# Wide gate products, no opening matmuls, and a new order of decay loads and joins in a decoder kernel

### Which function is being tuned?

```python
h = layernorm(x)
mixed = causal_conv4(h @ qkv_w.T)          # q, k, v: 8 heads of 128
bb, aa = h @ b_w.T, h @ a_w.T              # 8 + 8 gate columns per token
beta = sigmoid(bb)
g = -exp(A_log) * softplus(aa + dt_bias)
alpha = exp(g)
def step(S, inp):                          # per sequence and head
    S = S * alpha_t
    kv = k_t @ S
    S = S + outer(k_t, (v_t - kv) * beta_t)
    return S, q_t @ S
out = (rms(o) * norm_w * silu(z)) @ out_w.T
```

### What was edited?

It has four parts. (1) The 16 opening matmuls on the identity are dropped. The gates are computed with the 16 weight columns stationary and 448 tokens moving; ScalarE copies the 16x448 result to SBUF, and four transposes bring each group back to tokens as rows; VectorE then reads the gates group by group. (2) In the opening, TensorE's and VectorE's work of unit 0 is interleaved with the gates, and ScalarE's filter of unit 0 stands ahead of the softplus. (3) In SyncE's queue the decay load of unit 6 comes after the exchange of head 0 instead of before it, the load of unit 7 after unit 4's diagonal blocks instead of within that exchange, and GpSimd's part 0 of head 0's join comes after the mask of unit 5 instead of unit 6. (4) In the last eight units the rows 7 and 8 of the last head's inversion, its transposed copy and its exchange stand one unit later, and part 1 of the join stands at the start of a unit instead of at the end of the one before.

```diff
--- before.py
+++ after.py
@@ -50,7 +50,7 @@
 SIGNALS = """
 w_first kq_w0 kq_w1 vz_w0 vz_w1 w_moe w_x1 w_ffn x_in0 x_in1 x_in2 x_in3 c_ident c_ba c_gdn setup_dve setup_act setup_pool out_done hidden_w0 hidden_w1
 ln ln_rstd xn lnT lnT_act lnT_dve
-ba ba_in soft_plus gates
+ba ba_sb ba_t ba_in soft_plus gates
 zeros proj_kq tap_kq conv_kq proj_vz tap_v conv_v cum_ps cum_w cum_in0 cum_in1 logs kk tanh sz gamma gam kq N0 QG vtok W0
 nd_w0 nd_w1 ni_in c_in tri td_w pair_in pair off_w dn_in0 dn_in1 M_ps M R_ps R Y1 A Y2 less Y3 R_sum O squares o_var o_rstd On oT gated out gdn_x
 ctx0 ctx1 ctx_sum mask_in0 mask_in1 k_bias
@@ -152,6 +152,7 @@
     k.On = k.xn[:, 0:2, :].rearrange("p a b -> p (a b)")
     k.gate_rows = k.small[:, 0:8, :].rearrange("p a b -> p (a b)").rearrange("p (n h s) -> p n h s", n=2, h=HEADS)
     k.cum_rows = k.silu[:, :, :].rearrange("p a b -> p (a b)")[:, 2 * GT - T:2 * GT]
+    k.gate_cols = [k.big_b[0:16, n, :] for n in (3, 5)]
     k.gamma = k.big_a[0:T, 1, :]
     k.gam = [p3(k.big_a[0:T, n, :]) for n in (2, 3)]
     k.qT, k.kT = ([k.big_b[:, n, :] for n in pair] for pair in ((0, 6), (1, 4)))
@@ -320,7 +321,8 @@
     return (5, 0) if g % 2 else (3, 4)
 
 
-GATE_BANK = 6
+def gate_bank(g):
+    return (6, 7, 3, 4)[g]
 
 
 def start_dve_stats(dve, k, s, g):
@@ -353,10 +355,13 @@
 def start_dve_gate_in(dve, k, s):
     (y, t1, t2, bb), _, _, _, _ = start_tiles(k)
     dve.wait_ge(s["c_ba"], 48)
-    dve.wait_ge(s["ba"], NG)
-    ba = k.ps[0:T, GATE_BANK, 0:2 * ALL].rearrange("p (s c) -> p s c", s=B)
-    dve.tensor_tensor(y, ba[:, :, HEADS:], k.dt_bias[:, :].unsqueeze(1).to_broadcast([T, B, HEADS]), ALU.add)
-    dve.tensor_copy(bb, ba[:, :, 0:HEADS]).then_inc(s["ba_in"], 1)
+    for g in range(NG):
+        dve.wait_ge(s["ba_t"], g + 1)
+        ba = k.ps[0:T, gate_bank(g), GT:GT + G * 16].rearrange("p (g c) -> p g c", g=G)
+        at = slice(G * g, G * g + G)
+        dve.tensor_tensor(y[:, at, :], ba[:, :, HEADS:], k.dt_bias[:, :].unsqueeze(1).to_broadcast([T, G, HEADS]), ALU.add)
+        ins = dve.tensor_copy(bb[:, at, :], ba[:, :, 0:HEADS])
+    ins.then_inc(s["ba_in"], 1)
 
 
 def start_dve_gate_out(dve, k, s):
@@ -419,12 +424,17 @@
         pe.wait_ge(s["c_ba"], 48)
     pe.wait_ge(s["lnT_act"], g + 1)
     pe.wait_ge(s["lnT_dve"], g + 1)
+    for c in range(KD):
+        ins = pe.matmul(k.ps[0:16, gate_bank(g), 0:GT], k.ba_w[:, c, :], k.gdn_xT[:, g, c, :], start=(c == 0), stop=(c == KD - 1))
+    ins.then_inc(s["ba"], 1)
+
+
+def start_pe_tokens(pe, k, s, g):
+
+    pe.wait_ge(s["ba_sb"], g + 1)
     for j in range(G):
-        at = (G * g + j) * 2 * HEADS
-        for c in range(KD):
-            ins = pe.matmul(k.ps[0:T, GATE_BANK, at:at + 2 * HEADS], k.gdn_xT[:, g, c, j * T:(j + 1) * T], k.ba_w[:, c, :],
-                            start=(c == 0), stop=(c == KD - 1))
-    ins.then_inc(s["ba"], 1)
+        ins = pe.transpose(k.ps[0:T, gate_bank(g), GT + j * 16:GT + (j + 1) * 16], k.gate_cols[g % 2][:, PER_SEQ[j]], k.ident[0:16, 0:16])
+    ins.then_inc(s["ba_t"], 1)
 
 
 def start_act_copy(act, k, s, g):
@@ -432,6 +442,13 @@
     for c, done in enumerate(("lnT_act", "lnT_dve")):
         act.wait_ge(s["lnT"], nth(g, KD, c))
         act.activation(k.gdn_xT[:, g, c, :], k.ps[:, turn_banks(g)[c], 0:GT], ACT.Copy).then_inc(s[done], 1)
+
+
+def start_act_gates(act, k, s, g):
+    act.wait_ge(s["ba"], g + 1)
+    if g >= 2:
+        act.wait_ge(s["ba_t"], g - 1)
+    act.activation(k.gate_cols[g % 2], k.ps[0:16, gate_bank(g), 0:GT], ACT.Copy).then_inc(s["ba_sb"], 1)
 
 
 def start_act_soft_plus(act, k, s):
@@ -599,6 +616,8 @@
                 pe.wait_ge(s["N0"], earlier)
             project(k.kq_w[h % 2][:, K_], k.gdn_xT[:, g], k_bank, "proj_kq")
         elif slot == 2:
+            if a == 1:
+                pe.wait_ge(s["ba_in"], 1)
             if earlier > 0:
                 pe.wait_ge(s["QG"], earlier)
             project(k.kq_w[h % 2][:, Q_], k.gdn_xT[:, g], q_bank, "proj_kq")
@@ -619,6 +638,8 @@
             pe.wait_ge(s[f"vz_w{h % 2}"], 16 * (h // 2 + 1))
             if f:
                 pe.wait_ge(s["W0"], f)
+            else:
+                pe.wait_ge(s["ba_in"], 1)
             project(k.vz_w[h % 2][:, V_], k.gdn_xT[:, g], 3, "proj_vz")
         elif slot == 8:
             if is_late(f - 1):
@@ -708,18 +729,20 @@
             ins.then_inc(s["out"], 1)
 
     pe.wait_ge(s["c_ident"], 16)
-    for _ in range(16):
-        pe.matmul(ps[:, 7, 0:128], k.ident[:, :], k.ident[:, :], start=True, stop=True)
     start_pe_turn(pe, k, s, 0)
+    start_pe_gates(pe, k, s, 0)
     start_pe_turn(pe, k, s, 1)
-    start_pe_gates(pe, k, s, 0)
+    start_pe_tokens(pe, k, s, 0)
+    start_pe_gates(pe, k, s, 1)
     start_pe_turn(pe, k, s, 2)
-    start_pe_gates(pe, k, s, 1)
+    start_pe_tokens(pe, k, s, 1)
+    start_pe_gates(pe, k, s, 2)
+    keys(0, 0)
     start_pe_turn(pe, k, s, 3)
-    start_pe_gates(pe, k, s, 2)
+    start_pe_tokens(pe, k, s, 2)
     start_pe_gates(pe, k, s, 3)
-    for slot in (0, 2):
-        keys(0, slot)
+    keys(0, 2)
+    start_pe_tokens(pe, k, s, 3)
     keys(1, 0)
     keys(0, 4)
     pe.wait_ge(s["c_gdn"], 96)
@@ -857,12 +880,16 @@
     act.wait_ge(s["c_ba"], 48)
     act.activation(k.decay[:, :], k.decay[:, :], ACT.Exp).then_inc(s["setup_act"], 1)
     start_act_copy(act, k, s, 0)
+    start_act_gates(act, k, s, 0)
     start_act_copy(act, k, s, 1)
+    start_act_gates(act, k, s, 1)
     start_act_copy(act, k, s, 2)
+    start_act_gates(act, k, s, 2)
     start_act_copy(act, k, s, 3)
+    start_act_gates(act, k, s, 3)
     act.wait_ge(s["c_gdn"], 96)
+    keys(0, 0)
     start_act_soft_plus(act, k, s)
-    keys(0, 0)
     keys(0, 2)
     start_act_cum(act, k, s)
     act.wait_ge(s["setup_pool"], 1)
@@ -1004,10 +1031,10 @@
         start_dve_scale(dve, k, s, g - 1)
     start_dve_scale(dve, k, s, NG - 1)
     dve.wait_ge(s["c_gdn"], 96)
+    keys(0, 2)
     start_dve_gate_in(dve, k, s)
+    keys(0, 3)
     start_dve_gate_out(dve, k, s)
-    keys(0, 2)
-    keys(0, 3)
     for a in range(1, AHEAD + 1):
         for slot in (2, 4, 3, 10):
             if a == 1 and slot == 2:
@@ -1066,6 +1093,11 @@
         h4, h3, h2 = head_due(u, 4), head_due(u, 3), head_due(u, 2)
         if h4 is not None:
             rows(h4, range(1, 4))
+        if h3 is not None:
+            rows(h3, range(7, HALF + 2))
+            rows_first(dve, k, s, h3)
+        if h2 is not None:
+            join(dve, k, s, h2, 1)
         solve(u, "less")
         tail(u - 1, 3)
         if not more:
@@ -1076,13 +1108,10 @@
             solve(u + 1, "M")
             values(u + 1, 9)
         if h4 is not None:
-            rows(h4, range(4, HALF + 2))
-            rows_first(dve, k, s, h4)
+            rows(h4, range(4, 7))
         if h2 is not None:
             join(dve, k, s, h2, 3)
         tail(u - 1, 5)
-        if h3 is not None:
-            join(dve, k, s, h3, 1)
     cross_head_dve(dve, k, s, 0, 1)
     for slot in (3, 5):
         if slot == 5:
@@ -1127,7 +1156,7 @@
     for a in range(AHEAD):
         logs(a + 1)
         gammas(a)
-        if a == NG + 2:
+        if a == NG + 1:
             join(pool, k, s, 0, 0)
     for u in range(UNITS - AHEAD):
         h2 = head_due(u, 2)
@@ -1197,7 +1226,8 @@
         for e in range(2):
             sp.dma_start(square(half(k.C_full, e)), pairs(k.nd[h % 2, :, :, FIRST, SECOND])).then_inc(s["c_in"], 16)
 
-    def exchange(h, between=None):
+    def exchange(h):
+
 
         sp.wait_ge(s["tri"], SMALL_DONE * (h + 1))
         if h >= 2:
@@ -1210,8 +1240,6 @@
         for e in range(2):
             sp.dma_start(square(half(k.B_half, e)), pairs(k.tn[h % 2, 1, :, :, e * HALF:(e + 1) * HALF])).then_inc(s["pair_in"], 16)
             sp.dma_start(square(half(k.A_full, e)), pairs(k.td[h % 2, 0])).then_inc(s["pair_in"], 16)
-        if between is not None:
-            cumulative(between)
         sp.wait_ge(s["zeros"], 2)
         if h >= 2:
             sp.wait_ge(s["R_ps"], NG * (h - 1))
@@ -1251,7 +1279,7 @@
             if unit % NG == 0 and 1 <= unit // NG < HEADS - 1:
                 sp.wait_ge(s["proj_kq"], 2 * unit)
                 weights("kq", unit // NG + 1)
-            if is_unit(unit + 2) and unit not in (NG, NG + 1):
+            if is_unit(unit + 2):
                 cumulative(unit + 2)
             diagonal(unit)
             if unit % NG == NG - 1:
@@ -1260,10 +1288,7 @@
         if is_unit(f) and f % NG == 0 and 1 <= f // NG < HEADS - 1:
             sp.wait_ge(s["proj_vz"], 2 * f)
             weights("vz", f // NG + 1)
-        if unit == NG - 1:
-            cumulative(NG + 2)
-            exchange(0, NG + 3)
-        h = (head_due(u, 4) if is_late(u) else head_due(u, 3)) if u >= 0 else None
+        h = head_due(u, 3) if u >= 0 else 0 if unit == NG - 1 else None
         if h is not None:
             exchange(h)
         h = head_due(u, 2) if u >= 0 else None
```

### What does the profiler show before the change?

One profiled execution on the slowest core, in us unless ns is written; L12 is line 12 of the kernel. 1 busy time (PEld: TensorE's weight loads), 2 busy tenths in 40 slices (PEclk: granted clock), 3 DMA queues, 4 the chain that ended last, 5 costly groups with the idle time before them and its releaser, 6 DMA issues.

```text
span 1867.2 us, 39141 instructions
## 1 busy us (share of the span) xinstructions
PE 1796.4 (96%) x14764; PEld 1301.2 (70%) x14764; DVE 1188.1 (64%) x3209; ACT 692.4 (37%) x1812; POOL 655.4 (35%) x694
## 2 busy tenths in 40 slices
PE   6789999999989999999999999999999999999999
PEld 5457777776766666665445666666659979799698
DVE  4778888887657777777766676777764234243332
ACT  2234444443435555553001456565532122122221
POOL 2524444243226676664000366666624000000000
PEclk7989999999989999999999999999999999999999
DMA  6222212221031111110000010010040000000000
GB/s 202 48 42 42 45 30 42 41 37 26 13 118 52 34 45 37 33 44 12 1 1 1 11 33 23 22 32 22 12 181 1 8 3 1 11 1 1 11 1 10
DMA packets 106953, 61.94 MB, mean 33 GB/s; under 512 B 79944, under 2 KB 102800, under 8 KB 106000
## 3 DMA queue, kind: packets, MB, share of 16 engines
q1 hardware_dynamic: 106624, 59.39, 12.0%
q10 hardware_dynamic: 144, 0.06, 0.0%
HBM read 53.91 MB, written 5.51 MB: 32 GB/s over the span
## 4 chain that ended last, share of the span: by engine, by line
PE 79%; DVE 6%; issue 5%; POOL 5%; ACT 2%; DMA 2%; SPq 1%; DVEq 0%; ACTq 0%; POOLq 0%
PE ps L2515 18%; PE ps L1529 6%; PE ps L588 6%; PE ps L1551 5%; PE ps L2387 5%; PE ps L2047 5%; PE ps L1600 4%; PE ps L1568 4%; PE ps L2593 3%; PE ps L704 2%; POOL w L560 2%; PE ps L1585 2%; PE ps L1666 2%; PE ps L1538 2%; PE ps L1611 1%
## 5 line engine op out<-in xcount | busy, mean ns | idle before, releaser
L1960 POOL TENSOR_TENSOR h_w<-h_w 125x336 int32<-125x336 int32 x384 | 335.3, 902 | 205.1 <-ACT h_w L1759 205.1
L1845 DVE CUSTOM_DVE_ANT_0 h_w<-ps,h_w 112x375 f32<-112x375 f32 x512 | 262.7, 542 | 0.3 <-issue 0.3
L922 DVE SCALAR_TENSOR_TENSOR big_b<-ps,taps,big_b 128x444 f32<-128x444 f32 (+2 forms) x288 | 193.9, 674 | 55.6 <-ACT big_b L804 43.8
L1759 ACT ACTIVATE h_w<-ps 125x336 f32<-125x336 f32 x512 | 196.5, 464 | 21.9 <-PE ps L1551 21.7
L276 POOL TENSOR_TENSOR rstd<-var_eps,minus_half 112x4 f32<-112x4 f32 x12 | 12.2, 1016 | 406.5 <-DVE var_eps L263 406.5
L1551 PEld LDWEIGHTS ps<-h_w 32*125 32x125 f32 x3072 | 97.8, 184 | 68.6 <-issue 67.8
L1551 PE MATMUL ps<-h_w 32*125 32x112 f32 x3072 | 118.7, 283 | 12.4 <-DVE h_w L1845 8.3
L1529 PE MATMUL ps<-h_w 32*112 32x375 f32 x1024 | 121.0, 522 | 0.9 <-DVE h_w L1845 0.7
L588 PE MATMUL ps<-h_w,kq_w 128*128 128x448 f32 x256 | 112.3, 564 | 5.5 <-DVE h_w L942 5.5
L2047 PE MATMUL ps<-expert_w,big_a 128*112 128x512 f32 x256 | 113.6, 595 | 0.0
L1854 DVE TENSOR_TENSOR h_w<-h_w,ps 128x112 f32<-128x112 f32 x128 | 34.8, 272 | 121.6 <-PE ps L1538 121.6
(11 more groups left out here) (362 smaller groups left out, 3682.6 us busy)
## 6 DMA issues: line engine op xcount, KB each, us to landing
h_w<-in_h SPq DMA_DIRECT2D x2, 4096.0 KB, 17.6
kq_w<-in_ctxT SPq DMA_DIRECT2D x16, 375.0 KB, 3.7
h_w<-in_ctxT SPq DMA_DIRECT2D x16, 375.0 KB, 3.8
big_a<-decays SPq DMA_DIRECT2D x16, 196.0 KB, 3.1
w<-decays SPq DMA_DIRECT2D x16, 196.0 KB, 3.1
h_w<-in_mask SPq DMA_DIRECT2D x16, 164.1 KB
h_w<-in_maskT SPq DMA_DIRECT2D x16, 164.1 KB
kq_w<-in_kq_w SPq DMA_DIRECT2D x8, 256.0 KB, 3.1
```

Source lines behind the costliest of these rows:

```text
L922: dve.scalar_tensor_tensor(p3(dst)[:, :, i:], p3(ps[:, bank, 0:GT])[:, :, 0:T - i], k.taps[:, h, n, TAPS - 1 - i:TAPS - i], p3(dst)[:, :, ...
L1759: act.activation(k.PTx[(4 * Q + r) % RING][0:CK], ps[0:CK, turned_bank(Q, r), 0:NC * T], ACT.Exp).then_inc(s["exp"], 1)
L1845: dve.tensor_tensor_reduce(k.masked[r % 2], ps[0:T, score_bank(Q, r), 0:S2], k.mask_add[n % 2], -1.0, 3.0e38, ALU.add, ALU.min, k.neg_max[ ...
L1960: pool.tensor_tensor(P.bitcast(I32), P.bitcast(I32), k.mask_W[n % 2], ALU.mult).then_inc(s["weights"], 1)
```

### What were the times without the change?

| what | value |
|---|---|
| median of 3 runs | 1871.93 us (1868.54 to 1872.03) |
| profiled execution: own time | 1868.54 us |
| its span | 1867.2 us |
| TensorE matmul busy | 1796.4 us (96%) |
| VectorE busy | 1188.1 us (64%) |
| ScalarE busy | 692.4 us (37%) |
| GpSimd busy | 655.4 us (35%) |

### Did it help?

The edit cost 0.69% of the run time.

The changed kernel takes 1883.38 us (median of four; 1881.64 to 1888.5) beside 1870.24 us for the kernel before on the same chip: ratio 1.0069, 95% interval 1.005 to 1.009. It is slower by about 13 us. The profiled executions differ by as much, 1880.6 and 1867.2 us of span.

What follows compares the result with a forecast made beforehand. TensorE is 96% busy, but the change acts mostly in the pipeline's fill, whose delay shifts the end about as much. 1871.9 - 1 + 6.7 + 1 = 1878.6, put at 1877.5 us for delay made good; range 1868.5 to 1884.

Steps and rivals of the forecast that it cites:

- the opening: Start of the kernel: prefix product, at 35.53, comes between 2.5 us earlier and 3 us later, likeliest 1 us earlier.
- the fill: Pipeline filling: unit 6's decay load issued at about 86.4 instead of 70.86, joined blocks leave near 103.4, 6.7 us later.
- the end of the block: Last two inverse rows stand behind the residual add; exchange, join at 478.85 and TensorE's inputs come about 1 us later.
- made good: After the fill, work piled up ready may recover part of its delay: 1877.5 us instead of the summed 1878.6.
- VectorE's first filter would run beneath TensorE's gate work: In the opening, projections and VectorE's first filter run beneath the 16 transposes and ScalarE copies added to the gate products.
- the gate products cost about as much at the same clock: In the opening, two groups' 32 narrow passes took 6.02 us; a group's four 448-column passes cost about as much.
- The other side of the forecast: Clock full 10 us earlier, later load hidden: start's 2.5 us and faster projections remain, end at 1867; chance of faster 0.14.

### Why was the prediction right in direction and came out low?

The forecast was 1877.5 us, range 1868.5 to 1884, most likely slower; the kernel took 1883.4, slower by 0.69% (0.5 to 0.9%). The forecast started from 1871.9 us and thus said 5.6 us more; measured were 13.1 more than the 1870.2 of the kernel before. So the loss was over twice the forecast, and 1883.4 lies only 0.6 us inside the range. Its terms were 1 us less in the opening, 6.7 more in the fill, 1 more at the end of the block, and 1.1 made good. The largest miss is the opening, with 4.6 us more by the first exchange.

The main cause is the order in SyncE's queue. The decay load of unit 6 moved behind the exchange of head 0, which waits until VectorE has inverted that head's blocks. The load was issued at 91.07 us instead of 70.86, GpSimd was idle 21.31 us for it, and unit 5's mask, unit 7's projection and filter, the join and the first solve all stand behind that load. With nothing but the loads of units 6 and 7 put back, the kernel took 1873.4 us (ratio to the kernel before 1.0017 instead of 1.0069): nearly 10 of the 13 us. The Trainium skill, "DMA: Bandwidth & Descriptors", section "Anatomy of one DMA — SWDGE (gpsimd) path", says that a semaphore wait of a transfer happens on the issuing sequencer before dispatch. That section is on transfers issued by GpSimd, and the queue here is SyncE's; this case's trace agrees for it: the queue waited 6.4 us for VectorE's last inverse copy (75.4 to 81.8), took 9.2 us more for the exchange and a weight load, and only then issued the decay load. Its buffer had long been free: with both loads and the join put back it went out at 74.92.

Point by point:

- Forecast: the load moves to about 86.4, and the joined blocks leave 6.7 us later. The chain was named right and its size was a little low: 8.0 us beyond the opening's delay (12.6 less 4.6). Less the opening's 4.6 us, the load was issued at 86.5 and the mask ended at 92.9, near the 86.4 and 93.4 reckoned. The eight transfers named there as the exchange's last stores are loads of the exchanged blocks, which changes no term. What was missing is TensorE's clock: after 8.29 us of idling, unit 7's k projection took 3.33 us (at 98.36, with a granted clock of 0.50), where it took 1.68 us before the change (at 83.89), so its filter and the three join steps behind it came over a microsecond later than summed.
- Forecast: the prefix product comes between 2.5 us earlier and 3 us later, likeliest 1 us earlier. This step failed in sign. It came 3.5 us later in the profiled executions (35.53 to 39.07; 37.88 and 38.16 in two other runs with the same opening), and 4.6 us were missing by the first exchange. The further 1.1 us lie between the prefix product and the first decay load, which followed it after 3.44 us instead of 2.29; why is open. I held that VectorE's first filter would run beneath TensorE's gate work; it waited until 30.07 for ScalarE's copy, which stood behind the last gate copy, and so it lay between the transposes and the gate inputs, and the second filter lay between softplus and gate outputs. With only VectorE's order changed, to gate inputs, k filter, gate outputs, q filter, the product came at 33.54, 2.0 us earlier than before the change, since the k filter then ran under the softplus, and the kernel took 1879.0 us (1.0051, with an interval of 1.0036 to 1.0066 that overlaps the changed kernel's).
- Forecast: the gate products cost about as much at the same clock. True per group: 1.66 us in both kernels at the full clock, and 3.04 and 3.14 us where they ran at half of it. But the clock was not the same. Before, TensorE ran at half its clock from 17 to 30 us, under the 16-column passes; after, at the full one from 18 us on. That did not bring the gates earlier: with ScalarE's copy and the transposes behind them, the last gate columns left TensorE at 30.9 us, beside 28.6 before the change. The cost of the dropped opening matmuls was not in the sum at all: with them put back the first gate product took 1.66 us instead of 3.14 and the kernel 1879.1 us (1.0055, with an interval of 1.004 to 1.007 that overlaps the changed kernel's), so the 2.6 us are supported and not proved.
- Forecast: the end of the block comes about 1 us later. The last join came 15.0 us later than before the change where 13.7 was the delay carried in (a step of that stretch, at 457.78 before and 471.46 after), so 1.3 us were added. That part of the change alone, in the kernel before, added 1.2 us there and measured 1.0009 (1.0 to 1.0018).
- Forecast: part of the fill's delay may be made good. It was not: TensorE is busy for 99.5 of the 100 us from 200 to 300 in both kernels, so what is lost in the fill stays lost, and 12.6 us at the first join are 13.4 at the end. In between it was 15.0, at the last join; in the traces of all the runs the stretch behind that join moves the difference to the kernel before by anything from 1.6 us less to 1.0 more, so a single trace does not carry a gain of 1 or 2 us to the end.
- The moved join was taken as part of the fill and not priced by itself. In the traces it is a gain, of 2.5 us at the joined blocks; in the time it is likely one: with the loads put back the kernel takes 1873.4 us with part 0 of the join ahead of unit 7's log steps, and 1875.5 us with it behind them, with intervals that overlap (1.0007 to 1.0027 and 1.0021 to 1.0046).
- The other side of the forecast: the clock rises 10 us earlier, the late load is hidden, and it ends at 1867 us. The first half came true (full clock from 18 us on, where it had come back between 30 and 35, a stretch at 0.89), the second did not: the late load was not hidden under anything.

That the losses are two waits in a row on one chain, and so add, was shown by removing both: with the loads put back and VectorE's gate steps each ahead of a filter the kernel took 1868.2 us, ratio 0.9991 (0.9982 to 1.0), and the wide gate products, the missing opening matmuls, the moved join and the moved rows all stayed in. By the ratios the order on VectorE was worth 0.18% without the loads put back and 0.26% with them, 3.4 to 5 us.

Left open: what the wide gate products are worth by themselves, since no run had only them; what the kernel before's own order on VectorE, both gate steps ahead of both filters, would give with them; and how the loss divides between the loads of units 6 and 7.

### What carries over to other kernels?

In a queue that issues in order, a load's time is set by the wait that stands ahead of it: put loads whose buffers are free ahead of transfers that wait for compute, and look at which engine's idle time ends with them (21.31 us here). Where a new piece of work is laid "beneath" a chain, check in which order the engine that serves both takes them; two filters of 2.1 us each, put ahead of short gate steps, cost 3.4 to 5 us here. The best of the orders run puts the filter where VectorE would wait anyway, under the softplus. A delay in a pipeline's fill ahead of a saturated engine was paid in full at the end: 12.6 us at the first joined blocks were 13.4 at the end of the program.

### What did the runs show of the hardware?

TensorE's clock did not follow its busy share. The stretches of the kernel before, then of the kernel after (stretch, its length, busy us and instructions of PE, PEld, DVE, ACT and POOL, granted clock, DMA share, GB/s):

```profile
17.00:20.00 3.00, 3.00 (x19) 3.00 (x19) 1.38 (x4) 1.09 (x2) 1.56 (x2) 0.57 1.08 387
20.00:25.00 5.00, 5.00 (x29) 5.00 (x29) 0.00 (x0) 1.09 (x2) 1.56 (x2) 0.50 1.05 398
```

```profile
17.00:20.00 3.00, 2.60 (x14) 1.48 (x13) 1.61 (x5) 1.19 (x3) 0.51 (x2) 1.00 1.10 384
20.00:25.00 5.00, 4.54 (x21) 2.06 (x20) 0.00 (x0) 2.04 (x4) 2.89 (x2) 1.00 1.05 394
```

Before, TensorE was busy without a gap, with 16-column passes that each load 112 columns of weights, and its granted clock fell to 0.50 (1.2 GHz); after, it was busy for 4.54 of 5 us with 448-column passes and kept 1.00 (2.4 GHz).

At the very start the granted clock does not tell the truth of the passes. It reads 1.00 from 0 to 17 us with and without the opening matmuls (one other run of the kernel before has it lower from 13 us on), yet the first gate product took 3.14 us without them and 1.66 us with them. The Trainium skill, "TensorE: Matmul & The Clock Gate", section "What's actually happening", says that the throttled state is the default and activity releases it; by that rule the durations are right, and the runs agree with it. Without the opening matmuls the rise was also not at a fixed time: the second gate product took 1.66 us in the changed kernel and 3.15 us in the run with the loads put back and the gate steps first, where the granted clock reads 1.00 from 17 to 20 us as well.
